# A four-layer fused kernel: attention in another order, column sums two slots a product, both seams rearranged, one expert slot less

## The edit

First layer: a column sum was a product of one 64 x 64 block with a column of ones; two neighbouring slots (both halves) are now one product of a 128 x 128 block with two half columns. The copies of the sums, and the loads' chunks and order, change with it. Attention: on PE the transposes of the oldest group come before the scores, the values' products move behind the softmax's, the queries' sums stand in two halves around the transposes of y, and the keys' transposes come last; the scores wait for each copy by itself. On DVE the rank's copy and the residual sums move to other steps, the shift comes ahead of the moments, and on ACT the next rows stand ahead of the routed rows. At the first seam the first keys' copy is issued from the first layer's loop, and the scalar engine's table load moves from the attention to the experts. Experts: 135 slots in place of 136. At the last seam roots and normalisations of the first groups are issued in other slots and steps.

```diff
-SLOTS = 2 * B * N // P + NE
+SLOTS = 2 * B * N // P + NE - 1
 # first layer, PE
-                for slot in range(*slots(n).indices(T)):
-                    for a in range(2):
-                        rows = slice(N * a, N * a + N)
-                        m = eng.matmul(deg_ps[rows, slot:slot + 1], c.adj[rows, slot, :], c.ones[rows, 0:1], start=True, stop=True)
+                for slot in range(*slots(n).indices(T))[::2]:
+                    m = eng.matmul(deg_ps[:, slot:slot + 2], c.adj[:, slot:slot + 2, :].rearrange("p g n -> p (g n)"), c.halves[:],
+                                   start=True, stop=True)
 # first layer, DVE
-                eng.tensor_copy(deg[:, 1, cols], deg_ps[:, cols]).then_inc(dchain, 1)
...
+                swapped(deg[:, 1], deg_ps, cols, "g", "a")
+                eng.wait_ge(dchain, at + 1)
+                swapped(deg[:, 0], across, cols, "a", "g")
 # first layer, ACT
+                if isinstance(i, int) and i == G + 2:
+                    c.first_keys(eng)
 # attention, ACT
-            eng.preload_act_table_set("exp_and_others")
...
-                    eng.wait_ge(s.qkT_done, g + 1)
+                    eng.wait_ge(s.qkT_done, 2 * g + 1)
                     need(eng, s.s_done, g - 1)
-                    eng.activation(qT[:, 1 - b], qT_ps, ACT.Copy)
+                    eng.activation(qT[:, 1 - b], qT_ps, ACT.Copy).then_inc(s.qkT_ok, 1)
+                g = i - 1
+                if live(g):
+                    eng.wait_ge(s.qkT_done, 2 * g + 2)
                     eng.activation(kT[:, 1 - b], kT_ps, ACT.Copy).then_inc(s.qkT_ok, 1)
 # attention, PE: order in a step
-   hT, scores, fT, pT, qk, v, lg, y, yT, queries and keys, at, rank
+   hT, fT, scores, pT, qk, y, lg, v, queries(range(2)), yT, queries(range(2, GT)), at, keys, rank
 # attention, DVE: order in a step
-   place, moments, mx, s_sb, shift, turn, lg, y, normalise/choose, x1, rank, x
+   rank, place, shift, moments, mx, s_sb, turn, lg, y, (x), normalise/choose, x1, (x)   # x in even steps alone, both groups
 # experts
+        eng.preload_act_table_set("exp_and_others")
 # last round, ACT
+            head = isinstance(i, int) and i == 3
...
+            if isinstance(i, int) and i == 2:
+                for g in range(NORMALISED, PREPARED):
+                    rows_of(g, g)
+            if not head:
+                second_rows()
...
                 eng.activation(att[:], sim[:], ACT.Exp).then_inc(s.e_ok, 1)
+            if head:
+                second_rows()
 # loads
-        c.chunks, c.x_chunks = [(0, 2), (2, 8), (8, 12), (12, 16)], [(0, 1), (1, 3), (3, 9), (9, 16)]
+        c.chunks, c.x_chunks = [(0, 3), (3, 8), (8, 12), (12, 16)], [(0, 1), (1, 3), (3, 6), (6, 16)]
```

More of the change, by code:

```diff
@@ L203, in across_of, with swapped @@
                 return eng.tensor_reduce(across[:, slots(n)], c.adj[:, slots(n), :], AX, ALU.add)
+            def swapped(to, of, cols, x, y):
+                for p in range(2):
+                    for q in range(2):
+                        m = eng.tensor_copy(to[N * q:N * q + N, cols].rearrange(f"p (k {x}) -> p k {x}", **{x: 2})[:, :, p],
+                                            of[N * p:N * p + N, cols].rearrange(f"p (k {y}) -> p k {y}", **{y: 2})[:, :, q])
+                m.then_inc(dchain, 1)
             def degrees(n):
                 cols, at = slots(*chains[n]), n * 9
-                across_of(chains[n][-1]).then_inc(dchain, 1)
                 eng.wait_ge(colsum, chains[n][-1] + 1)
-                eng.tensor_copy(deg[:, 1, cols], deg_ps[:, cols]).then_inc(dchain, 1)
-                eng.wait_ge(dchain, at + 2)
-                for g in range(2):
-                    for a in range(2):
[L213 to L216, removed]
+                swapped(deg[:, 1], deg_ps, cols, "g", "a")
+                eng.wait_ge(dchain, at + 1)
+                swapped(deg[:, 0], across, cols, "a", "g")
                 eng.wait_ge(dchain, at + 3)
@@ L259, in body @@
                     m.then_inc(stats, 1)
+                if isinstance(i, int) and i in begin[1:]:
+                    degrees(begin.index(i))
                 g = i - 2
@@ L277, in body @@
                                       ALU.mult).then_inc(nb_ok, 1)
+                if isinstance(i, int) and i in begin:
+                    scales(begin.index(i))
                 g = i - 3
@@ L288, in body @@
                         if i == first - 1:
-                            degrees(n)
+                            across_of(chains[n][-1]).then_inc(dchain, 1)
+                            if n == 0:
+                                degrees(n)
                     if i == 0:
@@ L376, in body @@
                 b = q % 2
[L377 to L383, removed]
+                if isinstance(i, int) and i == 0:
+                    degrees(0)
                 if isinstance(i, int) and i == 1:
@@ L420, in body @@
                     m.then_inc(w_done, 1)
+                if isinstance(i, int):
+                    for n, loads in enumerate(chains[1:], 1):
+                        for k, load in enumerate(loads):
+                            if i == begin[n] - len(loads) + k:
+                                eng.wait_ge(dchain, 9 * n - 7)
+                                degrees(load)
             run(eng, body)
@@ L458, in fill_pads @@
         eng.memset(run[:], 0.0)
+        eng.memset(c.expert[:, SLOTS:], 0)
         eng.memset(meta[:], 0.0).then_inc(meta_ok, 1)
@@ L775, in first_rows, with keys_of, first_keys @@
             rows_of(eng, 0, 0)
+        def keys_of(eng, g, k):
+            eng.wait_ge(s.hT_done, g + 1)
+            need(eng, s.v_done, g - 1)
+            eng.activation(hT[:, k], hT_ps, ACT.Copy, scale=ln1[:, 0:1]).then_inc(s.hT_ok, 1)
+        def first_keys(eng):
+            eng.wait_ge(s.ready, 3)
+            keys_of(eng, 0, 0)
+        c.first_keys = first_keys
         c.first_sums, c.second_sums, c.first_shift = first_sums, second_sums, first_shift
@@ L850, in moments, with residual @@
                 moments_of(eng, g, k)
+            def residual(g, k):
+                eng.wait_ge(s.x1_ok, g + 1)
+                eng.tensor_tensor(c.x[:, tile4(g), :], c.x[:, tile4(g), :], f[:, k], ALU.add).then_inc(s.x_ok, 1)
             def body(i, q):
@@ L866, in body @@
                 if live(g) and q % 2 == 0:
+                    eng.wait_ge(s.rank_done, g + 1)
+                    if isinstance(g, int) and g == EARLY_GROUPS + 1:
+                        c.read_early(eng)
+                    eng.tensor_tensor(rank[:], rank_ps, c.tab[:, T_REGION:T_REGION + NE].unsqueeze(1)
+                                      .broadcast_to([P, TB, NE]), ALU.add).then_inc(s.rank_got, 2)
+                g = i - 5
+                if live(g) and q % 2 == 0:
                     route(g, 1, ahead, (q - 1) % U // 2)
@@ L870, in body @@
                         ahead(t)
+                g = i
+                if live(g) and not started:
+                    eng.wait_ge(s.rr_ok, 2 * g + 2)
+                    need(eng, s.h_ok, g - 1)
+                    shift_of(eng, g, b)
                 if live(i + 1) and not started:
@@ L882, in body @@
                                       .broadcast_to([P, H, GT, N]), ALU.subtract).then_inc(s.centred, 1)
[L883 to L887, removed]
                 g = i - 1
@@ L895, in body @@
                     eng.wait_ge(s.qk_done, g + 1)
-                    need(eng, s.qkT_done, g)
+                    need(eng, s.qkT_done, 2 * g)
                     eng.tensor_tensor(o, qk_ps, cos.broadcast_to(shape), ALU.mult)
@@ L921, in body @@
                                       rcp[:].unsqueeze(3).broadcast_to([P, 2, 2 * H, HD]), ALU.mult).then_inc(s.y_ok, 1)
+                g = i - 4
+                if live(g) and q % 2 == 0:
+                    residual(g, q)
                 if live(i):
@@ L924, in body @@
                     need(eng, s.fT_done, i - 3)
+                    need(eng, s.x_ok, i - 3)
                 def normalise(t):
@@ L948, in body @@
                     eng.tensor_tensor(fq, at_ps, fq, ALU.add).then_inc(s.x1_ok, 1)
[L949 to L955, removed]
                 g = i - 3
-                if live(g):
-                    eng.wait_ge(s.x1_ok, g + 1)
-                    eng.tensor_tensor(c.x[:, tile4(g), :], c.x[:, tile4(g), :], f[:, (q + 1) % U], ALU.add).then_inc(s.x_ok, 1)
+                if live(g) and q % 2 == 0:
+                    residual(g, (q + 1) % U)
             pipeline(eng, body, LAG + 1, groups=G - 1, unroll=U, lead=U + 1)
@@ L1008, in body @@
                 g = i - 1
[L1009 to L1012, removed]
+                if live(g) and not (isinstance(i, int) and i == 1):
+                    keys_of(eng, g, 1 - b)
                 g = i - 4
@@ L1022, in body @@
                     eng.activation(pT[:, 1 - b], pT_ps, ACT.Copy).then_inc(s.pT_ok, 1)
+                g = i
+                if live(g) and not (isinstance(i, int) and i == 0):
```

(110 more changed lines are left out.)

14 lines of the change are left out of this document (5 added, 9 removed).

## What the kernel has to compute

```python
x = x + gnn0(layernorm(x), adj)      # softplus(xn @ Ws + (I - s_out * adj * s_in) @ xn @ Wn)
x = x + moe0(layernorm(x))           # below
x = x + gnn1(layernorm(x), nodemask, adj)   # softmax(masked ((m @ W) @ m.T) * adj) @ m
x = x + ffn1(layernorm(x))           # shared MLP + top 2 of 4 experts

def gnn0_scales(adj):
    d_out, d_in = adj.sum(1), adj.sum(2)
    return rsqrt(d_out), rsqrt(d_in)          # 0 where the sum is 0

def moe0(x):
    h = rmsnorm(x, ln1)
    q, k, v = rope(h @ wq.T), rope(h @ wk.T), h @ wv.T     # 4 heads, 2 of keys and values
    x = x + softmax(causal(q @ k.T / sqrt(HD))) @ v @ wo.T
    flat = rmsnorm(x, ln2)
    w = top2_normalised(softmax(flat @ router.T))          # 8 experts
    return x + sum(w[:, e] * ((silu(flat @ w1[e].T) * (flat @ w3[e].T)) @ w2[e].T) for e in range(8))
```

## The kernel as it stood

| | |
|---|---|
| median of 3 runs | 974.75 us (969.89 to 978.98) |
| the profiled execution: own time, span | 969.59 us, 967.8 us |
| granted TensorE clock, mean | 0.971 |
| busy over the span: PE, DVE, ACT, POOL | 844.0, 710.8, 580.9, 460.4 us |
| 0 to 101 us, first graph layer: PE, DVE busy | 78.2, 70.7 us |
| 130 to 340 us, attention: PE, DVE, ACT busy | 179.6, 159.9, 141.6 us |
| 356 to 672 us, experts: PE busy | 301.7 us |
| 672 to 715 us, seam to the last round: PE busy | 28.4 us |
| 715 to 968 us, last round: PE busy | 231.4 us |

### Profiler output for the unedited kernel

How to read it: one execution, slowest core, us unless ns; L and a number is a source line. 1 busy time by engine, 2 the same in 40 slices (tenths; PEclk the granted TensorE clock), 3 DMA queues, 4 the chain that set the end, 5 groups by cost and what they waited for, 6 DMA issues and landing times.

```text
span 967.8 us, 26671 instructions
## 1 busy us (share of the span) xinstructions
PE 844.0 (87%) x8354; PEld 705.6 (73%) x8355; DVE 710.8 (73%) x2421; ACT 580.9 (60%) x1450; POOL 460.4 (48%) x610
## 2 busy tenths in 40 slices
PE   4979788888889749899999999987599999899986
PEld 4867677877778649899999999977356565565644
DVE  4778778787788568878777778765578878787643
ACT  2667677677666535556565665654466757666653
POOL 3568323777776777756555565555212121121200
PEclk9999899999999979999999999999899999999999
DMA  9800000111111134234422224111111212111000
GB/s 199 266 8 1 1 2 5 44 37 36 43 40 39 43 83 119 69 81 117 101 60 63 58 59 151 54 44 42 35 35 34 66 34 66 34 38 41 12 23 22
DMA packets 76327, 55.73 MB, mean 58 GB/s; under 512 B 28386, under 2 KB 69943, under 8 KB 76087
## 3 DMA queue, kind: packets, MB, share of 16 engines
q1 hardware_dynamic: 66519, 36.47, 14.9%
q0 software_dynamic: 8448, 17.45, 5.4%
q10 hardware_dynamic: 1248, 0.46, 0.2%
HBM read 31.65 MB, written 22.69 MB: 56 GB/s over the span
## 4 chain that ended last, share of the span: by engine, by line
PE 62%; DVE 19%; issue 7%; POOL 4%; ACT 4%; DMA 1%; SPq 1%; DVEq 0%; ACTq 0%; POOLq 0%
PE d_ps L1379 18%; PE d_ps L1387 9%; PE e_ps L1930 5%; PE e_ps L1934 3%; PE b_ps L1177 3%; PE e_ps L2005 3%; PE e_ps L2003 2%; PE e_ps L1961 2%; DVE b_mx L877 2%; PE d_ps L1370 2%; PE b_ps L1160 2%; POOL rows L995 2%; PE b_ps L1140 2%; DVE b_s_sb L881 2%; DVE e_st L1576 1%
## 5 line engine op out<-in xcount | busy, mean ns | idle before, releaser
L1379 PE MATMUL d_ps<-d_rT,d_ws 128*128 128x128 f32 x1632 | 208.5, 278 | 9.5 <-DVE d_ws L1447 5.6
L1379 PEld LDWEIGHTS d_ps<-d_rT,d_ws 128*128 128x128 f32 x1632 | 195.2, 194 | 13.0 <-DVE d_ws L1447 6.1
L1281 POOL DMA_INDIRECT rows<-d_y,d_home x136 | 135.4, 995 | 114.8 <-DVE d_home L1443 83.6
L995 POOL DMA_INDIRECT rows<-b_flat,b_slot x112 | 110.8, 990 | 33.5 <-issue 32.2
L1387 PE MATMUL d_ps<-w,d_hid 128*128 x816 | 114.9, 277 | 1.2 <-DVE d_hid L1456 1.1
L1404 ACT ACTIVATE d_y<-d_ps 128x128 f32<-128x128 f32 x136 | 37.7, 278 | 124.8 <-PE d_ps L1387 109.6
L1452 DVE SCALAR_TENSOR_TENSOR d_u<-d_th,d_ps 128x384 f32<-128x384 f32 x136 | 75.2, 553 | 48.4 <-ACT d_th L1417 46.8
L1387 PEld LDWEIGHTS d_ps<-w,d_hid 128*128 128x128 f32 x816 | 102.6, 193 | 2.7 <-issue 2.7
L1589 POOL TENSOR_SCALAR e_minus<-e_mv 128x4 f32<-128x4 f32 x32 | 7.4, 231 | 204.0 <-DVE e_mv L1582 203.9
L1598 ACT ACTIVATE e_z<-x,e_shift,e_rstd 128x128 f32 (+1 forms) x128 | 52.6, 483 | 48.3 <-POOL e_shift L1594 48.3
L1456 DVE SCALAR_TENSOR_TENSOR d_hid<-d_u,d_ps 128x384 f32<-128x384 f32 x136 | 75.3, 554 | 5.5 <-PE d_ps L1379 0.3
(11 more groups left out here) (293 smaller groups left out, 2015.6 us busy)
## 6 DMA issues: line engine op xcount, KB each, us to landing
d_rows<-rows SPq DMA_DIRECT2D x136, 65.0 KB
e_got<-rows SPq DMA_DIRECT2D x16, 512.0 KB, 4.0
out<-x SPq DMA_DIRECT2D x16, 256.0 KB, 2.3
w<-in_w SPq DMA_DIRECT2D x1, 2728.0 KB
rows<-d_y,d_home POOLq DMA_INDIRECT x136
rows<-b_flat,b_slot POOLq DMA_INDIRECT x128, 2.4
masked<-in_nodemask SPq DMA_DIRECT2D x16, 128.0 KB
adj<-in_adj SPq DMA_DIRECT2D x8, 128.0 KB
```

The source lines that it names most:

```text
L995: eng.indirect_dma_start(c.routed, bass.IndirectOffsetOnAxis(ap=slot[:, par, k, t:t + 1], axis=0), flat[:, par, t, :], None).then_inc(scat ...
L1281: eng.indirect_dma_start(c.dram["rows"], bass.IndirectOffsetOnAxis(ap=home[:, g % (2 * U):g % (2 * U) + 1], axis=0), y[:, q, :], None).the ...
L1379: m = eng.matmul(out[:, cols], ws[:, b, k, cols], rT[:, b], start=True, stop=True)
```

## On the chip

The edit saved 3.5% of the run time.

The changed kernel takes 939.43 us, the median of 4 runs (937.9 to 942.39), against 972.88 us (969.89 to 978.98, 4 runs): 33.4 us less, a ratio of 0.9652 with a 95% interval of 0.9597 to 0.9707. The forecast was 956 us, 943 to 970.

A forecast was written before the change was run, and what follows sets the result against it. The matrix engine sets the attention's pace, its waits alternating with vector steps; 13 + 3 + 1.5 + 2.1 + 2 = 21.6 us off 974.75 gives about 953, said as 956 us, 8 in 10 between 943 and 970.

The forecast's parts named there:

- The attention: Matrix engine's waits for y (17.6 us) and for s_sb (8.7 us): about half of each filled, 13 us less.
- The last seam: Normalisation ahead of the softmax's exponent, 2.40 us of it on the chain: moved behind, it gives 2 us.
- The first seam: From graph layer to attention: earlier first keys' copy (3.1 us wait) and moved table load (1.28 us) give 3 us.
- The column sums: First layer's longest piece, 5.29 us on the chain: a quarter as many products halve it; 1.5 us after extra copies.
- One slot less: Expert loop: one period less, 663.81 - 661.69 = 2.1 us.
- The strongest way to the other side: Attention: scalar engine's in-order queue delays scores 1.5 us in each of 16 groups; 24 us go back, about 977 us.
- The discount: Whole kernel: some filled gaps only move to another engine, so 956 us is said in place of about 953.

## Looking back

### Why the prediction was wrong

The forecast was 956 us with a range of 943 to 970; the kernel took 939.4. The direction held, the size did not: 18.8 us forecast (from 974.75 us), 33.4 us measured. The main cause of the outcome is the attention stage in its new order: put alone into the kernel before, it took 950.2 us against 975.8 us, 25.6 us less. The second is the earlier roots at the last seam: alone they took 967.8 us, 8.0 us less. Together that is about the whole result, so the other parts of the change come to about nothing between them.

- **The attention, forecast at 13 us, half of each of two waits of the matrix engine: for y, the normalised sums, and for s_sb, the exponent's input. This term of the sum was the most mis-sized.** It is the right stage with the wrong size. From the first y to the last the trace went from 207.8 to 190.0 us, 17.8 us: the matrix engine's idle time fell by 13.5 us, and its busy time by 4.3 us, which the forecast had put at nothing and whose cause stays open. That the idle part is near 13 us is luck. Not half of each wait was filled: the wait for s_sb went almost whole, from 8.7 to 1.1 us, the one for y fell from 17.6 to 5.4 us, and the next one, for the copy of y's transposes, grew from 1.4 to 7.0 us. The medians give the attention alone still more, 25.6 us where its trace gives 19.7. The kernel before usually ran at a lower granted clock than in its trace (a median of 0.955 in 13 runs, 0.971 in the trace), the one with the new attention alone at 0.966 to 0.968; that this is the difference is not shown.
- **Which move fills which wait.** The forecast put the wait for s_sb down to scores that now wait for each copy by itself. It is the values' products, moved behind the softmax's: they are written where the scores lie, so they waited until the vector engine had read the scores for s_sb. With the values', the router's and the queries' products of the matrix engine all back at their old places, the kernel took 953.6 us, 14.2 us more, and the waits for y and s_sb were 17.5 and 9.2 us again. With the queries alone in one piece it took 943.4 us, 3.9 us more: the wait for y rose from 5.4 to 17.5 us, but the wait for the copy of y's transposes fell from 7.0 to 1.4 us. A filled wait of 12 us was worth about 4 us, since the work that filled it was taken from the next wait.
- **The last seam, forecast at 2 us for moving a normalisation behind a softmax. Here a whole mechanism was missed.** The same edit takes the roots five slots earlier, and the forecast read only the normalisation in it. In the trace before, the vector engine waited twice, 3.8 us each, for the late roots before it could overwrite the single buffer of moments, and the expert loop stood behind it. These 7.6 us were in the trace. With the roots early alone the loop took 302.1 us in place of 311.1 us; with the roots late again in the changed kernel the waits are back and the loop takes 310.3 us in place of 301.3 us. The moved normalisation itself was not isolated: from the last expert product to the end it is 300.8 us in the changed kernel and 300.9 us before, 298.9 to 300.3 us in the four other traces with the new orders of this seam and 301.2 and 302.7 us in the two others with the old ones. That fits 2 us or less.
- **The first seam, forecast at 3 us for the first keys' copy and the table load.** It gave nothing, and cost about 3 us up to the first y. The matrix engine's wait for the copy fell from 3.1 to 0.8 us, and one of 5.0 us for the first rotation came: the vector engine was busy with the first layer's last sums, a normalisation and statistics until then. The early copy also stands ahead of the first layer's last softplus on the scalar engine and makes it, and these sums, about 1.5 us late. Counted from the attention's first normalised rows, the first y came after 32.5 us with the early copy and after 29.3 us with copy and load put back; that kernel took 935.7 us, 3.7 us less, with overlapping intervals. The forecast took a wait on one engine for time on the path and did not ask what the next step's engine was doing, nor what the copy would push back on its own.
- **The column sums, forecast at 1.5 us from products that halve.** The products did not halve: for the same 16 slots they took 1.84 us in place of 2.03 us, with a quarter as many. From the first group's softplus to the last group's, the first layer took 71.3 us in three traces with the old layer, 70.6 to 70.8 us in four with the changed one, and 69.7 us with the keys' copy and the table load put back. So the layer gave about 1.6 us, near the forecast and for another reason, and the early copy took 1 us of it; which of its edits gave it was not separated.
- **One slot less, forecast at 2.1 us.** Not isolated. The expert loop with early roots took 302.1 us with 136 slots and 300.4 to 302.7 us in four traces with 135, so the scatter is as large as the term.
- **The strongest way to the other side**, a delay of the scores by 1.5 us a group, did not come: the steady groups became shorter, 190.0 us in place of 207.8 us.
- **The discount** of 3 us for gaps that move to another engine was taken off on top of the halves. It was right in kind, for the first seam and for the copy of y's transposes, and wrong for the total.

### What to carry to other kernels

Read every edit of a change against the waits of the engine that it can release, also where it only moves a small instruction to an earlier slot: a buffer with one copy turns a late reader on an idle engine into a stall of the whole loop. A wait that looks free to fill is worth its length only if the work that fills it does not come out of the next wait, so count the work between each pair of waits before and after. And a product that starts earlier gains nothing until the engine that reads it is free, while the instruction that was moved ahead for it pushes back what stands behind it on its own engine; ask for both orders first.

### What the runs showed of the hardware

The early keys' copy at the first seam also went with a lower clock. In the changed kernel the matrix engine runs the first queries' and keys' products early and then stands idle for 5.0 us, until the vector engine has done the first rotation. Behind that the granted clock was 0.57 over 107 to 111 us, and 0.66 over 116 to 121 us (columns: window, length, PE, PEld, DVE, ACT and POOL busy with counts, granted clock, DMA share, GB/s):

```profile
107.00:111.00 4.00, 4.00 (x22) 4.00 (x23) 2.89 (x15) 0.88 (x2) 0.91 (x3) 0.57 0.00 0
...
116.00:121.00 5.00, 4.36 (x39) 4.22 (x36) 4.16 (x18) 1.73 (x4) 0.42 (x2) 0.66 0.01 3
```

With the copy put back behind the first layer, the stretches of the second group's products:

```profile
107.50:112.00 4.50, 3.47 (x81) 2.71 (x79) 2.62 (x6) 2.88 (x7) 1.84 (x2) 1.00 0.00 0
112.00:117.00 5.00, 4.31 (x59) 3.96 (x59) 4.80 (x18) 3.33 (x6) 0.00 (x0) 1.00 0.02 3
```

The 0.66 has only waits of 1.1 and 0.6 us just ahead of it, which stand in the kernel with the late copy too, at 1.00; why the clock was low there is not shown. Over the whole stretch from the first rotation to the first y, the four traces with the early copy had 0.80 to 0.85, the four with the late one, the kernel before among them, 0.92 to 0.93.

The table load took 1.28 us, and in the trace of the kernel before the next activation starts 0.01 us behind it:

```profile
101.42 1.28 ACT L1001 ACT_TABLE_LOAD   x1
...
102.71 0.69 ACT L1012 ACTIVATE b_hT<-b_ps,b_ln 128x512 f32<-128x512 f32 x1
```

The Trainium skill (ScalarE: Activation LUTs, "What ACT_TABLE_LOAD costs") gives 1283 ns for the load and 1380 ns more for a drain. The load agrees. No drain of that length stands on either side of it here: the activation before it ended at 101.40 us.
